# Four opening and six closing iterations of a graph network pipeline written out flat, with the weight preparation as calls of their own

## The diff under test

Iterations 4 to 30 stay as they are. On each engine the steps of iterations 0 to 3 become a flat list `opening()`, those of iterations 31 to 36 a flat list `closing()`. The weights' scaling is taken out of the steps of group 0 and becomes calls `weights(a0, n)` in the opening lists; the operations in it are the same. In the opening the order of the steps differs from before on every engine: loads of x, statistics and turns of later groups stand earlier. In the closing the order of the existing steps is mostly the old one (SyncE's and a few of VectorE's steps move). The `keep_busy` products are no longer part of `layer0` and `layer2`: 52 instead of 77 in the opening, 162 instead of 55 in the closing, from the point at which layer 0 of the last group is done.

```diff
+OPENING, CLOSING = 4, 6
-            for i in range(ITERS):
+            for i in range(OPENING, ITERS - CLOSING):
                 iteration(Group(i))
...
@@ SyncE @@
+            def opening():
+                a0, a1, a2, a3, a4 = (Group(n) for n in range(5))
+                turn0(a0, 0)
+                load(a1, 0)
+                turn0(a0, 1)
+                turn0(a1, 0)
+                turn0(a1, 1)
+                load(a2, 0)
+                turn1(a0, 0)
+                turn1(a0, 1)
+                turn0(a2, 0)
+                spill_keys(a0, 0)
+                turn0(a2, 1)
...
@@ TensorE @@
-            def prepare_weights(step):
+            @for_group
+            def weights(g, step):
+                if not g.first():
+                    return
...
@@ TensorE, the end of layer0 @@
-                if g.first():
-                    prepare_weights(step)
-                    keep_busy(PV, (5, 5, 2, 2, 3, 1, 3, 40)[step])
-                elif g.n == 1:
-                    keep_busy(PV, (4, 4, 1, 2, 2, 0, 3, 0)[step])
...
@@ TensorE, the end of layer2 @@
-                if g.n == NG - 1:
-                    if step == 0:
-                        pe.wait_ge(R0.drained.sem, R0.drained.at(g, 8))
-                    keep_busy(R0, (2, 2, 2, 3, 24, 2, 0, 20)[step])
...
@@ TensorE @@
+            def opening():
+                layer0(a0, 0)
+                keep_busy(PV, 4)
+                layer0(a0, 1)
+                keep_busy(PV, 4)
+                layer0(a0, 2)
+                weights(a0, 0)
+                weights(a0, 1)
+                layer0(a0, 3)
+                keep_busy(PV, 3)
...
+                layer0(a0, 7)
+                keep_busy(PV, 3)
+                layer0(a1, 0)
+                keep_busy(PV, 9)
+                layer0(a1, 1)
+                keep_busy(PV, 6)
+                layer0(a1, 2)
+                keep_busy(PV, 9)
+                layer0(a1, 3)
+                keys(a0, 0)
+                layer0(a1, 4)
+                queries(a0, 0)
+                layer0(a1, 5)
+                layer0(a1, 6)
+                keys(a0, 1)
+                layer0(a1, 7)
+                keep_busy(PV, 2)
+                queries(a0, 1)
+                layer0(a2, 0)
+                values(a0, 0)
+                layer0(a2, 1)
+                scores(a0, 0)
...
@@ TensorE @@
+            def closing():
...
+                scores(z1, 0)
+                pe.wait_ge(R0.drained.sem, R0.drained.at(z0, 8))
+                keep_busy(R0, 2)
+                turn_probs(z2, 7)
+                weigh_values(z2, 2)
+                scores(z1, 1)
+                weigh_values(z2, 3)
+                values(z1, 1)
+                keep_busy(R0, 3)
+                project_out(z2, 0)
+                keep_busy(R0, 3)
+                layer2(z3, 5)
...
+                layer2(z1, 7)
+                keep_busy(R0, 21)
+                layer3(z1, 0)
+                keep_busy(R0, 3)
+                layer3(z1, 1)
+                keep_busy(R0, 4)
+                layer2(z0, 0)
+                keep_busy(R0, 2)
...
+                layer2(z0, 4)
+                keep_busy(R0, 18)
+                layer2(z0, 5)
+                keep_busy(R0, 3)
+                layer2(z0, 6)
+                keep_busy(R0, 5)
+                layer2(z0, 7)
+                keep_busy(R0, 20)
+                layer3(z0, 0)
+                keep_busy(R0, 3)
+                layer3(z0, 1)
...
@@ ScalarE @@
+            def opening():
+                weights(a0, 0)
+                weights(a0, 1)
+                layer0(a0, 0)
+                weights(a0, 2)
+                layer0(a0, 1)
+                norm0(a1, 0)
+                weights(a0, 3)
...
@@ VectorE @@
+            def opening():
+                weights(a0, 0)
+                layer0(a0, 0)
+                weights(a0, 1)
+                norm0(a1, 0)
+                layer0(a0, 1)
+                weights(a0, 2)
+                weights(a0, 3)
+                layer0(a0, 2)
...
+                layer0(a0, 5)
+                weights(a0, 8)
+                layer0(a0, 6)
+                weights(a0, 9)
+                layer0(a0, 7)
+                norm1(a0, 0)
+                weights(a0, 10)
+                layer0(a1, 0)
+                weights(a0, 11)
+                layer0(a1, 1)
+                norm0(a2, 0)
+                weights(a0, 12)
+                weights(a0, 13)
+                weights(a0, 14)
+                layer0(a1, 2)
+                weights(a0, 15)
...
@@ GpSimd @@
+            def opening():
+                norm0(a1, 0)
+                split0(a1, 0)
+                squares(a0, 0)
+                split0(a1, 1)
+                invert_norm(a0, 0)
+                weights(a0, 0)
+                norm1(a0, 0)
...
@@ every engine @@
+            opening()
             iterations(iteration)
+            closing()
```

More of the change, by code:

```diff
@@ new lines, in closing @@
+            def closing():
+                z5, z4, z3, z2, z1, z0 = (Group(NG - 1 - n) for n in reversed(range(6)))
+                spill_queries(z2, 0)
+                stack_keys(z2, 0)
+                stack_queries(z2, 0)
+                turn0(z0, 0)
+                turn0(z0, 1)
+                turn1(z1, 0)
+                spill_keys(z2, 1)
+                turn1(z1, 1)
+                spill_queries(z2, 1)
+                stack_keys(z2, 1)
+                stack_queries(z2, 1)
+                turn2(z3, 0)
+                store(z5, 0)
+                spill_keys(z1, 0)
+                turn2(z3, 1)
+                spill_queries(z1, 0)
+                stack_keys(z1, 0)
+                stack_queries(z1, 0)
+                spill_keys(z1, 1)
+                turn1(z0, 0)
+                turn1(z0, 1)
+                spill_queries(z1, 1)
+                stack_keys(z1, 1)
+                stack_queries(z1, 1)
+                turn2(z2, 0)
+                store(z4, 0)
+                spill_keys(z0, 0)
+                turn2(z2, 1)
+                spill_queries(z0, 0)
+                stack_keys(z0, 0)
+                stack_queries(z0, 0)
+                spill_keys(z0, 1)
+                spill_queries(z0, 1)
+                stack_keys(z0, 1)
+                stack_queries(z0, 1)
+                turn2(z1, 0)
+                store(z3, 0)
+                turn2(z1, 1)
+                turn2(z0, 0)
+                store(z2, 0)
+                turn2(z0, 1)
+                store(z1, 0)
+                store(z0, 0)
@@ L849, in square, with high_parts, weights @@
                     .then_inc(done, 1)
[L851 to L855, removed]
+            def high_parts(splits, done):
+                for parts, value, name in splits:
+                    activation(parts[0], value, ACT.Copy, scale=column(w_scale, name)).then_inc(done, 1)
+            @for_group
+            def weights(g, step):
+                if not g.first():
+                    return
+                if step < len(LATER_SPLITS):
+                    _, value, name = LATER_SPLITS[step]
+                    if step == 0:
                         act.wait_ge(weights_loaded, ALL_WEIGHTS)
@@ L877, in _ @@
             high_parts(FIRST_SPLITS, first_act)
+            def opening():
+                a0, a1, a2, a3 = (Group(n) for n in range(4))
+                weights(a0, 0)
[5 more added lines that the diff above has]
+                weights(a0, 3)
+                layer0(a0, 3)
+                weights(a0, 4)
+                layer0(a0, 4)
+                weights(a0, 5)
+                layer0(a1, 0)
+                norm1(a0, 0)
+                layer0(a1, 1)
+                weights(a0, 6)
+                weights(a0, 7)
+                weights(a0, 8)
[3 more added lines that the diff above has]
+                norm0(a2, 0)
+                layer0(a1, 3)
+                keys(a0, 0)
+                layer0(a1, 4)
+                queries(a0, 0)
+                keys(a0, 1)
+                queries(a0, 1)
+                layer0(a2, 0)
+                norm1(a1, 0)
+                layer0(a2, 1)
+                values(a0, 0)
+                exps(a0, 0)
+                exps(a0, 1)
+                norm0(a3, 0)
+                layer0(a2, 3)
+                exps(a0, 2)
+                probs_out(a0, 0)
+                keys(a1, 0)
+                exps(a0, 3)
+                layer0(a2, 4)
+                keys(a1, 1)
+                queries(a1, 0)
+                exps(a0, 4)
+                probs_out(a0, 2)
+                exps(a0, 5)
+                exps(a0, 6)
+                queries(a1, 1)
+                probs_out(a0, 4)
+                exps(a0, 7)
+                attention_out(a0, 0)
+                probs_out(a0, 6)
@@ new lines, in closing @@
+            def closing():
+                z5, z4, z3, z2, z1, z0 = (Group(NG - 1 - n) for n in reversed(range(6)))
+                norm1(z2, 0)
+                layer0(z1, 0)
+                softmax2(z5, 0)
+                attention_out(z4, 1)
```

(426 more changed lines are left out.)

383 lines of the change are left out of this document (344 added, 39 removed).

## What the kernel has to compute

```python
h = relu(layernorm(x)); x = x + L0(h, adj)   # rel = adj.T * (h Wq^T)(h Wk^T)^T, rows normalised; rel @ (h Wv^T)
h = relu(layernorm(x)); x = x + L1(h, adj)   # 8 heads: softmax(q k^T / sqrt(32) + (1 - adj) * -1e9) @ v, then @ Wo + bo
h = relu(layernorm(x)); x = x + L2(h, adj)   # h W; softmax(leaky_relu(s1 + s2) * adj) @ hW + beta * hW; elu
h = relu(layernorm(x)); x = x + L3(h, adj)   # max over neighbours of adj @ h, plus b, relu
```

## Where the time went without the edit

| | before |
|---|---|
| median of three runs | 1312.18 us (1311.62 to 1314.4) |
| the profiled execution: its own time, span | 1311.73 us, 1309.9 us |
| mean granted TensorE clock | 0.983 |
| busy: PE, DVE, ACT, POOL | 1195.8, 1105.0, 1109.4, 979.7 us |

### Its profile

The page is one execution under the profiler, slowest core; times in us unless marked ns, Lnnn a source line. Parts: engine busy times, 40 slices in busy tenths (PEclk is TensorE's granted clock), DMA queues, the critical chain, the costliest instruction groups (busy, mean ns, idle before and its releaser), DMA issues.

```text
span 1309.9 us, 33911 instructions
## 1 busy us (share of the span) xinstructions
PE 1195.8 (91%) x10419; PEld 856.4 (65%) x10419; DVE 1105.0 (84%) x4729; ACT 1109.4 (85%) x3673; POOL 979.7 (75%) x1260
## 2 busy tenths in 40 slices
PE   6789999999999999999999999999999999997756
PEld 4456776677667776666676766776677766775532
DVE  3557899999999999999999999999999999988742
ACT  3368999999999999999999999999999999988742
POOL 2458788888888888888878888888878888876531
PEclk9999999999999999999999999999999999999878
DMA  4255555566555565566555555565655655544210
GB/s 127 49 137 145 130 138 139 136 148 162 150 137 136 130 162 136 128 158 162 137 131 136 147 143 140 140 162 148 140 136 127 162 136 131 154 130 130 66 33 32
DMA packets 314212, 172.56 MB, mean 132 GB/s; under 512 B 213296, under 2 KB 297520, under 8 KB 314032
## 3 DMA queue, kind: packets, MB, share of 16 engines
q1 hardware_dynamic: 314032, 170.39, 51.9%
HBM read 69.67 MB, written 50.33 MB: 92 GB/s over the span
## 4 chain that ended last, share of the span: by engine, by line
PE 35%; ACT 34%; DVE 11%; issue 10%; POOL 7%; DMA 2%; SPq 0%; POOLq 0%; ACTq 0%; DVEq 0%
PE R L495 18%; ACT h L730 14%; ACT probs L805 9%; PE PT L583 4%; PE R L636 4%; PE O L495 3%; ACT att L840 3%; DVE att2b L1167 3%; POOL rstd L1300 2%; POOL h_part_high L1314 2%; ACT hp L718 2%; DVE attT_low L1131 2%; PE R L631 1%; DMA hT_low<-h_part_low 1%; ACT q L724 1%
## 5 line engine op out<-in xcount | busy, mean ns | idle before, releaser
L805 ACT ACTIVATE probs<-scores,negmax 128x128 f32<-128x128 f32 x1024 | 396.5, 393 | 47.3 <-DVE negmax L1112 47.2
L1394 POOL TENSOR_TENSOR probs<-probs,rsums 128x512 f32<-128x512 f32 x256 | 267.4, 1045 | 43.0 <-DVE rsums L1122 43.0
L730 ACT ACTIVATE h<-x,shift,rstd 128x256 f32<-128x256 f32 x512 | 264.7, 590 | 32.0 <-POOL shift L1302 32.0
L1112 DVE CUSTOM_DVE_ANT_0 scores<-S,mask 128x128 f32<-128x128 f32 x1024 | 234.3, 285 | 8.0 <-PE S L574 3.1
L1316 POOL TENSOR_TENSOR h_part_low<-h,h_part_high 128x1024 f16<-128x1024 f32 x96 | 205.1, 2137 | 5.5 <-issue 0.2
L805 ACT ACTIVATION_READ_ACCUMULATOR probs<-scores,negmax 128x1 f32 x1024 | 198.3, 194 | 0.0
L1025 DVE BATCH_NORM_STATS2 stats<-x 128x6 f32<-128x256 f32 x512 | 185.2, 414 | 9.4 <-DMA x<-in_x 4.9
L1314 POOL CAST h_part_high<-h 128x1024 f16<-128x1024 f32 x96 | 99.4, 1036 | 92.5 <-ACT h L730 92.5
L583 PE MATMUL PT<-ident,probs 128*128 128x128 f32 x1024 | 157.9, 277 | 5.9 <-POOL probs L1394 3.7
L583 PEld LDWEIGHTS PT<-ident,probs 128*128 128x128 f32 x1024 | 119.4, 144 | 24.6 <-issue 10.6
L1300 POOL TENSOR_TENSOR rstd<-veps,minus_half 128x4 f32<-128x4 f32 x128 | 129.4, 1011 | 0.0
(11 more groups left out here) (184 smaller groups left out, 3614.4 us busy)
## 6 DMA issues: line engine op xcount, KB each, us to landing
k_stack<-k_spill SPq DMA_DIRECT2D x192, 128.0 KB, 2.8
q_stack<-q_spill SPq DMA_DIRECT2D x192, 128.0 KB, 2.9
x<-in_x SPq DMA_DIRECT2D x32, 512.0 KB, 4.4
k_spill<-k SPq DMA_DIRECT2D x64, 256.0 KB, 3.2
q_spill<-q SPq DMA_DIRECT2D x64, 256.0 KB, 2.3
out<-x SPq DMA_DIRECT2D x32, 512.0 KB, 3.2
hT_high<-h_part_high SPq DMA_TRANSPOSE x96, 3.2
hT_low<-h_part_low SPq DMA_TRANSPOSE x96, 3.2
```

Source lines behind the costliest of these rows:

```text
L730: activation(h[n][:, b, :], x[:, b, :], ACT.Relu, bias=shift[n][:, b:b + 1], scale=rstd[n][:, b:b + 1]).then_inc(h_ready[n].sem, 1)
L805: last = activation(probs[:, u % 4, h, :], scores1[:, u % 2, h, :], ACT.Exp, scale=-1.0, bias=negmax[:, u, h:h + 1], accum_out=sums[:, u, ...
L1112: last = v.tensor_tensor_reduce(scores1[:, u % 2, h, :], S.tensor[:, h * N:(h + 1) * N], mask1[:], -1.0, BIG, ALU.add, ALU.min, negmax[:, ...
L1394: p.tensor_tensor(probs[:, u % 4, :, :], probs[:, u % 4, :, :], rsums[:, u, :].unsqueeze(2).to_broadcast([P, HQ, N]), ALU.mult)\
```

## A guess before measuring

The middle runs at TensorE's pace and stays unchanged; chains of waits, not busy time, bound filling and emptying. 1312 less 11 (opening) less 4 (closing) gives 1297 us, range 1286 to 1306.

## Measured

The edit saved 1.6% of the run time.

The changed kernel takes 1292.78 us (median of 4 runs, 1291.64 to 1295.2), the kernel before 1312.24 us on the same chip: ratio 0.9844, 95% interval 0.9833 to 0.9856, some 19.5 us less. The profiled execution's span goes from 1309.9 to 1291.5 us, 18.4 us less.

What follows compares the result with a forecast made beforehand.

Steps and rivals of the forecast that it cites:

- 11 of them in the opening: Opening: group 1's statistics, load and turn drawn forward were to save 11 us.
- 4 in the closing: Closing: order stays, filling products keep TensorE's clock up; 4 us were to be saved.
- Further gain behind the first scores is small: Opening, after group 0's first scores: little more to gain, since TensorE is soon busy 19.10 of 20 us.
- 12.5 us of filling products and waits, less 2: Opening, before first scores: 8.80 us filling products and 3.66 us wait go; group 1's earlier split costs group 0 some 2.
- ten pieces of 0.44 us less 0.5: Closing: some ten six-product pieces on the chain save 0.44 us each, 4.4 us; new fillers give back about 0.5.
- The 1.29 us: Closing: time taken for six products and their fillers at the lower clock, against 0.85 us at full clock.
- The strongest way to the other side: Group 1's work delays group 0 some 4 us, unrecovered; 107 more closing fillers cost about 2: 1318 us; chance of slower 0.07.

## Looking back

### Why the prediction came out: the sum held, its steps only in part

Forecast were 1297 us (1286 to 1306); measured were 1292.78 us. The gain was 19.5 us where 15 were forecast, 11 of them in the opening and 4 in the closing.

**The main cause: layer 0 of groups 1 and 2 comes in time.** Every engine takes its list in order, so a late tile stops all that stands behind it. The lists of the filling stage were those of the steady stage, in which group 2's statistics stand behind group 0's keys and group 1's behind the weights' sums. With the opening lists alone the kernel took 1299.99 us against 1312.71 us: 12.7 of the 19.5 us. With group 2 put back alone 7.8 us of the gain were gone, with group 1 and the weights put back alone 7.3 us. That is 15.1 us together against 12.7 us. Each of these gains has an interval of 2 us and more to either side, so it is not shown that the two parts do anything but add. The filling products removed from the opening were not tried alone. The 40 in front of group 1's first product held nothing up: behind them TensorE waited another 3.66 us, for a step of VectorE, which was at the weights' low parts from 49.47 to 55.56 us.

**Where the prediction failed: "Further gain behind the first scores is small".** It took the opening's 11 us from ahead of the first scores: 12.5 us of filling products and waits, less 2. Ahead of them only 5.1 us were gained (76.82 to 71.75 us). Up to group 1's second product the step held: it came 11.3 us earlier (56.35 to 45.02 us). But group 0's keys came 8.0 us earlier, not 10.5, as they then waited for VectorE's last low part of the weights (TensorE idle 1.58 us before the keys); and 2.95 us of that were paid again between keys and scores (12.56 us before, 15.51 us after), for the two products of group 2 that now stand there. With group 2 put back this stretch was 12.51 us. The other 6.9 us came behind the first scores, between them and the eighth (26.8 us before, 19.9 us after). The prediction argued from TensorE's busy share at 100 to 120 us, 19.10 of 20 us, a stretch that begins when the eighth scores (103.58 us) are nearly there, and overlooked what stands at 77 to 80 us in the same trace: the engine idle for group 2's turned tile, then working at a lower clock. The same busy share stands after the change (18.57 of 20 us), in a stage that by then has come 12 us further. The two misses, 5 us too much ahead of the first scores and 7 us too little behind, nearly cancel; that the opening's sum came so close is luck in that part.

**The closing: the mechanism held, the size was off.** The prediction said that the filling products keep the clock and are worth about 4 us, ten pieces of 0.44 us less 0.5. They were worth 6.5 us: with the new closing order but only the 55 filling products of before, the kernel took 1299.70 us, as much as without any closing lists (1299.99 us), and the granted clock was back at 0.92, 0.76 and 0.67 in three stretches of 20 us where the changed kernel has 1.00, 1.00 and 0.91. The piece itself was misread. The 1.29 us that the prediction took for six products of layer 2 and their fillers are the six products alone; the two fillers have lines of their own in the chain of the kernel before:

```profile
1274.56 0.85 PE R L484 x2
...
1276.70 0.85 PE R L484 x2
```

So six products and fillers took 2.14 us there. From one batch's first product to the next it is 1.40 us after the change, where the fillers run beside ScalarE's copy. The four batches became 2.1 us shorter, 0.5 us each. The count of ten pieces has no line behind it. In the two traces the closing is 5.3 us: 1.1 us up to the last group's `residual1`, where layer 3 of the third group from the end stands, 0.7 us in layer 3 of the second from the end, 2.1 us in those four batches with the fillers between them, 1.5 us in the last group's layer 3. So 3.3 of the 5.3 us are layer 3's, which the prediction did not name: the last group's two halves took 1.69 and 2.05 us at a granted clock of 0.55 before, and 1.12 and 1.10 us at 1.00 after.

The two levels can be read from the spacing of dense 128x512 products in the trace before: 0.215 us from one start to the next at full clock, 0.43 us at the lower. The Trainium skill, "TensorE: Matmul & The Clock Gate", in "Wait — 56ns, not 53.3ns?", has 215.7 and 426.7 ns for 512 columns at 2.4 and 1.2 GHz; the trace agrees.

**The strongest way to the other side did not happen.** It had group 0 delayed by group 1's work on VectorE and GpSimd, with no gain to follow. A delay was there: the squares of group 0 on GpSimd started at 32.82 us instead of 29.85 us. But its norm sums came at 36.79 us against 36.87 us, as VectorE no longer had group 1's statistics ahead of them. And the additional fillers in the closing cost little: in the last 57 us they hold 2.6 us of the chain of waits, against 1.7 us for the fillers in the last 60 us of the kernel before, and with them the kernel was 6.5 us faster.

### What to carry to other kernels

A software pipeline's steady list can be a poor list for filling it (12.7 us here; for the emptying, new lists without new filling products brought nothing that can be measured): look there for the step that an engine waits for at the head of its list, and ask which other engine's list holds its input back. A busy share near 100% in a stretch says nothing of when that stretch begins, so sum the gain along a chain of named events (first keys, first scores, last scores) and not up to the first of them only. In the emptying, filling products in front of the waits can be worth several microseconds (6.5 us here), if the work of the last chain runs at the lower clock without them.

### What was not expected of the hardware

The clock fell even with fillers. Before layer 3 of the second group from the end the changed kernel issues 21 of them, and the timeline of PE after still has

```profile
1246.16 4.69 PE L577 MATMUL R<-A_high 128*128 128x512 f16 x21
...
1253.06 2.08 PE L731 MATMUL R<-h,adj_T 128*128 128x512 f32 x2 [2.21 <-ACT h L1138]
```

2.08 us, at a granted clock of 0.50, for two products that take 1.10 to 1.13 us at full clock elsewhere, after 2.21 us in which the engine stood still. Nor does the same work always get the same clock. In four kernels the last group's layer 3 stands behind 20 fillers in a row and a wait of 1.87 or 1.88 us: its first half took 1.12 us in the changed kernel and in the one with the new closing order and the old fillers, but 1.65 us with the opening lists alone and 1.69 us in the kernel before. Whether more fillers in front of these waits would pay was not tried.
